# Products that nobody reads in TensorE's waits, and two ScalarE copies in another order

## What was changed

TensorE gets a function `keep_busy` that multiplies the identity by the first columns of the constants and writes to a PSUM bank whose content is not read afterwards. It is called between the steps, 1 to 9 products at a time, each time ahead of a wait. On ScalarE the copy of the adapter's input of group 3 (`down_in(3)`) and the last norm's evacuation of group 2 (`last_norm(2)`) change places; TensorE's own order of the two is kept.

```diff
+            def keep_busy(n, bank, width=BLK):
+
+                for _ in range(n):
+                    mm(ps[:, bank, 0:width], ident, consts[:, 0:width], start=True, stop=True)
+
...
+            pe.wait_ge(EV["x3"], 3)
+            keep_busy(1, 1)
             last_norm(2)
             down_in(3)
+            keep_busy(1, 1)
             down(3)
+            keep_busy(1, 1, D)
             expert(3)
+            keep_busy(1, 1, D)
             up(3)
             logits(0)
             rows(range(0, 2))
+            keep_busy(5, 1)
             last_norm(3)
             rows(range(2, 4))
+            keep_busy(4, 1)
             logits(1)
             rows(range(4, 8))
+            keep_busy(4, 1)
 
             pe.wait_ge(oh_done, 1)
...
                     if t % (NT // 2) == 0:
+                        keep_busy(1 if k + t else 9, 3)
                         pe.wait_ge(pick_done, 2 * k + t // (NT // 2) + 1)
...
+            keep_busy(9, 3)
             pe.wait_ge(route_done, 1)
...
             rows_in(0, 0)
+            keep_busy(1, 3)
             layer1(0, 0)
...
+            down_in(3)
             last_norm(2)
-            down_in(3)
             adapter(3)
```

## The program it belongs to

```python
x = x + ff                                            # end of the attention block
...
hidden = gelu(x @ down_W.T + down_b)                  # the adapter: 256 -> 64
hidden = hidden @ Wsel + bsel + domain_emb[idx]       # 64 -> 64
x = layernorm(hidden @ up_W.T + up_b + x) * ln_gamma + ln_beta
...
h = layernorm(x) * ln_g + ln_b                        # over features
h = (h - h.mean(1)) * rsqrt(h.var(1) + 1e-08)         # over the rows of a sequence
h = h * gamma[:, None, :] + beta[:, None, :]
probs = softmax(h_flat @ router_w)                    # 2048 rows x 8 experts
gates, idx = top_k(probs, 2)
...
hid = relu(einsum('nd,edf->nef', h_flat, exp_w1) + exp_b1)
eout = einsum('nef,efd->ned', hid, exp_w2) + exp_b2
return x + einsum('ned,ne->nd', eout, combine)
```

## Where the time went without the edit

| what | before |
|---|---|
| time, median of 3 runs (lowest to highest) | 1193.36 us (1190.99 to 1193.88) |
| profiled execution, its own time | 1190.65 us |
| its span | 1188.8 us |
| mean granted TensorE clock | 0.957 |
| PE busy | 1086.4 us, 91% |
| ACT busy | 773.4 us, 65% |
| DVE busy | 706.9 us, 59% |
| chain that ended last, PE's share | 81% |

### Profiler output for the unedited kernel

The page is one execution under the profiler, slowest core; times in us unless marked ns, Lnnn a source line. Parts: engine busy times, 40 slices in busy tenths (PEclk is TensorE's granted clock), DMA queues, the critical chain, the costliest instruction groups (busy, mean ns, idle before and its releaser), DMA issues.

```text
span 1188.8 us, 27899 instructions
## 1 busy us (share of the span) xinstructions
PE 1086.4 (91%) x10360; PEld 851.7 (72%) x10360; DVE 706.9 (59%) x1371; ACT 773.4 (65%) x1433; POOL 625.1 (53%) x470
## 2 busy tenths in 40 slices
PE   3888999999999999989999899998628999999995
PEld 3546777777776777767777567656528999999995
DVE  6635666666665666656663305346666778787872
ACT  3446888888887888868885232343216878787872
POOL 4837777778899777757773000000023545454533
PEclk9998999999999999999999999999558999999998
DMA  9498787899889897788871000010365787878752
GB/s 272 142 403 293 249 251 251 256 324 325 266 270 295 296 303 249 252 306 247 250 253 42 0 1 1 1 36 1 111 209 180 203 258 204 263 202 254 211 143 27
DMA packets 107234, 240.68 MB, mean 202 GB/s; under 512 B 14848, under 2 KB 55808, under 8 KB 107136
## 3 DMA queue, kind: packets, MB, share of 16 engines
q1 hardware_dynamic: 96032, 222.57, 56.9%
q0 software_dynamic: 11104, 16.71, 6.9%
HBM read 218.20 MB, written 18.94 MB: 199 GB/s over the span
## 4 chain that ended last, share of the span: by engine, by line
PE 81%; DVE 6%; DMA 4%; POOL 3%; ACT 3%; issue 2%; SPq 1%; POOLq 0%; DVEq 0%; ACTq 0%
PE ps L1006 22%; PE ps L779 20%; PE ps L723 10%; PE ps L712 7%; PE ps L878 5%; PE ps L705 4%; PE ps L885 3%; DMA k_parts<-arena_b 2%; POOL arena_b L536 1%; PE ps L854 1%; SPq L343 1%; PE ps L686 1%; PE ps L837 1%; DVE tail L1462 1%; PE ps L998 1%
## 5 line engine op out<-in xcount | busy, mean ns | idle before, releaser
L1420 DVE CUSTOM_DVE_ANT_0 arena_b<-ps,arena_b 128x1024 f32<-128x1024 f32 x256 | 304.1, 1223 | 159.8 <-PE ps L712 141.9
L1159 ACT ACTIVATE arena_pt<-ps 128x512 f32<-128x512 f32 x512 | 291.1, 594 | 98.9 <-PE ps L779 98.9
L779 PE MATMUL ps<-consts,arena_b 128*128 128x128 f32 x2048 | 286.4, 282 | 1.1 <-ACT arena_pt L1159 0.7
L536 POOL TENSOR_TENSOR arena_b<-arena_b,MN 128x1024 f32<-128x1024 f32 x128 | 274.0, 2140 | 13.9 <-DMA arena_b<-in_fside 12.4
L779 PEld LDWEIGHTS ps<-consts,arena_b 128*128 128x128 f32 x2048 | 220.4, 142 | 84.4 <-issue 73.8
L543 POOL TENSOR_SCALAR arena_b<-arena_b,rowmax 128x1024 f32<-128x1024 f32 x128 | 143.3, 1120 | 122.6 <-DVE rowmax L1420 122.2
L1143 ACT ACTIVATE arena_b<-arena_b,rowmax 128x512 f32<-128x512 f32 x256 | 183.5, 717 | 9.4 <-DVE rowmax L1420 9.3
L608 POOL DMA_INDIRECT out_rows<-ysb,ctxT x46 | 90.0, 1957 | 124.2 <-DVE ysb L1709 114.2
L723 PE MATMUL ps<-arena_pt,V 128*32 128x128 f32 x4096 | 138.3, 276 | 0.0
L723 PEld LDWEIGHTS ps<-arena_pt,V 128*32 128x32 f32 x4096 | 104.1, 109 | 45.9 <-issue 45.8
L593 POOL DMA_DIRECT2D out_rows<-arena_qk x1 | 0.8, 794 | 222.3 <-ACT arena_pt L1224 222.3
(11 more groups left out here) (235 smaller groups left out, 1763.0 us busy)
## 6 DMA issues: line engine op xcount, KB each, us to landing
arena_b<-in_fside SPq DMA_DIRECT2D x256, 512.0 KB, 4.7
arena_b<-in_e_w SPq DMA_DIRECT2D x46, 1024.0 KB, 6.4
q_parts<-arena_b SPq DMA_DIRECT2D x8, 512.0 KB, 6.9
k_parts<-arena_b SPq DMA_DIRECT2D x8, 512.0 KB, 8.8
QF<-q_parts SPq DMA_DIRECT2D x8, 512.0 KB, 6.9
QF<-k_parts SPq DMA_DIRECT2D x8, 512.0 KB, 10.4
QF<-q_parts SPq DMA_DIRECT2D x16, 256.0 KB, 5.2
QF<-k_parts SPq DMA_DIRECT2D x16, 256.0 KB, 5.3
```

Source lines behind the costliest of these rows:

```text
L536: tt(SC[:, j, :], SC[:, j, :], m.rearrange("p a k -> p (a k)"), ALU.add).then_inc(masked, 1)
L779: last = pe.transpose(ps[:, 4 + half, t * P:(t + 1) * P], SC[:, j, half * BLK + t * P:half * BLK + (t + 1) * P], ident)
L1159: go(PT[:, e, r, half * BLK:(half + 1) * BLK], ps[:, 4 + half, :], ACT.Exp, scale=-1.0).then_inc(exp_done, 1)
L1420: v.tensor_tensor_reduce(out=SC[:, j, :], in0=ps[:, 2 * (j % 2):2 * (j % 2) + 2, :].rearrange("p a k -> p (a k)"), in1=SC[:, j, :], scale= ...
```

## Expected

A dependence chain set by VectorE, ScalarE and a gather bounds the stretch, TensorE waiting at a fallen clock; gains sum to 9.6 us (about 1184), less 2 us for dips: 1186 us, range 1181.5 to 1191.

## On the chip

About level: a run takes 0.28% less time than it did.

| what | before | after |
|---|---|---|
| time, median (lowest to highest), 18 runs each | 1193.26 us (1190.13 to 1195.63) | 1189.94 us (1184.33 to 1192.66) |
| ratio, 95% interval | | 0.9972 (0.9962 to 0.9982) |
| profiled execution, its own time; span | 1190.65; 1188.8 us | 1190.11; 1188.2 us |
| mean granted TensorE clock | 0.957 | 0.971 |
| PE busy | 1086.4 us | 1107.5 us |

A forecast was written before the change was run, and what follows sets the result against it.

The forecast's parts named there:

- 9.6 us if the clock holds: Last feed-forward product to first expert: all gains summed with TensorE's clock held, 9.6 us, giving about 1184 us.
- 2 us taken off for dips: Narrow logits products may let the clock dip and leave fillers running past their wait: 2 us less gain.
- The first expert, forecast 2.4 us: First 24 expert products: 5.26 us before, 2.88 us at full clock, so 2.4 us won if the clock holds.
- The logits, forecast 3.4 us: Second logits, 7.01 us before: 3.4 us won if the clock holds.
- The lists, forecast as part of 3.6 us won by smaller products: List, count and transposing products and the adapter's last one, 8.6 us on the chain: about 3.6 us won together.
- The size of a filler, forecast 0.97 us: One 512-wide filler costs 0.97 us at full clock; nine fill 8.7 us of the 9.6 us wait before the lists.
- The five fillers ahead of the last norm: Stacks of four or five fillers were claimed to fit their waits at full clock, as the nine do.
- ScalarE's new order, forecast 0.2 us won: Copy done earlier on ScalarE: some 0.2 us won, both copies on one 2.4 us stretch, TensorE's transposes then binding.
- The rival, stacks of four, nine and nine overrunning at half clock by 3 to 7 us each: Clock falls despite fillers, these stacks overrun, no product gains: about 1204 us; slower by over 0.3% given 0.07.

## Review

### Why the prediction of the gain was too high

The direction held, and so did the mechanism at the first expert; ahead of it the clock did not hold, and less was won. The forecast was 7.4 us less: 9.6 us if the clock holds, and 2 us taken off for dips. Measured are 3.3 us, from 1193.26 to 1189.94 us, ratio 0.9972 (0.9962 to 0.9982). **The step that failed is the 2 us taken off for dips:** some 6 us of the 9.6 did not come. The clock was to be held, but for dips, from the last feed-forward product to the first expert. In each of the six traces that have the fillers ahead of the logits and the lists it fell ahead of or within the first logits and again within or right behind the second ones, and in five of the six in the lists too.

- **Main cause.** The gain is made by the last two calls, the nine fillers while the rows are gathered and the one ahead of the first expert. With these alone the kernel took 1190.29 us against 1192.82 us (0.9982, 0.9967 to 0.9996); with everything but these, 1192.72 us (0.9994, 0.9974 to 1.0014). All fillers up to the lists, with ScalarE's new order, thus win nothing that can be measured: what they give where the clock is up they take back where it is down.
- **The first expert, forecast 2.4 us:** 2.1 us. Its first 24 products went from 5.26 to 3.16 us. Right.
- **The logits, forecast 3.4 us:** 0.4 us in the profiled execution of the change (7.01 to 6.62 us), since the clock fell about half a microsecond after they began. In three other traces with fillers ahead of them they took 3.70 to 3.75 us. The size was right for a clock that holds; that it would hold through them was not.
- **The lists, forecast as part of 3.6 us won by smaller products:** 1.2 us lost from the count to their end (19.26 to 20.46 us). Once the clock is at 0.50, the filler between two groups takes 1.9 us and a group's products 1.5 us on the chain, 3.4 us together, where VectorE delivers a group in 2.2 us. So the filler itself became the wait. With eleven products ahead of the lists and six ahead of the logits the clock stayed at 1.00 in the traced execution, this stretch took 17.91 us, and the kernel 1185.95 us. The size of a filler, forecast 0.97 us, came out at 0.88 us: nine took 7.89 us and ended 1.9 us short of the work. But with eleven alone the clock still fell in the lists in the traced execution, so that pause is not the whole reason. Of the other terms of the 3.6 us, the count (1.24 to 0.73 us), the adapter's last product (2.40 to 1.99 us) and the transposes of the gathered rows (1.10 to 0.65 us) did shrink with the clock in the profiled execution.
- **The five fillers ahead of the last norm:** forecast to fit their wait. That wait was 2.44 us in the kernel before, and five are 4.8 us at the forecast's own price: they fit only if the first logits ahead of them run at full clock, and in no trace did these do so throughout. They ran about 1 us into the work behind them in the profiled execution, and made that stretch 2.8 us longer than before in three other traces, where the clock had fallen earlier. With two in place of five it was 0.2 us longer than before in a trace where the clock fell just as early, yet the kernel took 1189.83 us, no less than the change.
- **ScalarE's new order, forecast 0.2 us won:** 0.55 us lost, 21.78 us against 21.23 us for the adapter in each of the five traces with it. It was costed by its copies alone. Gelu needs a table load of 1.28 us, which before fell into the wait for the adapter's first product; with the last norm's copies behind the adapter's, it ends only 0.6 us after that product and holds Gelu up. With the old order put back alone the kernel took 1187.18 us.
- **Not forecast:** the next expert's 96 products, 13.26 to 11.77 us in the profiled execution, since the clock no longer fell ahead of them. In four of the six other changed kernels' traces it fell there as before (13.3 us).
- **The rival, stacks of four, nine and nine overrunning at half clock by 3 to 7 us each:** overrunning fillers did take much of the gain, but not these. The four ahead of the logits and the nine ahead of the lists ended 1.7 and 1.9 us early in the profiled execution; the five ahead of the last norm and the single ones between the groups of the lists were too long.

What stays open is what fixes the place at which the clock falls. From trace to trace it fell at another point of the same chain: ahead of or within the first logits, half a microsecond to four microseconds after the second logits began, early, late or not at all in the lists. No run here fixed the place. How much of the spread of the change's 18 times, 8.3 us, comes from that is not shown: 26 executions of the kernel before spread over 7.3 us, and in the eight traces the adapter's last product of group 2, ahead of all that changed, began anywhere between 804.1 and 807.0 us. The Trainium skill ("TensorE: Matmul & The Clock Gate", section "Part 1: The HAM clock gate") says that the number of slow products differs from run to run of one kernel. The change's 18 executions agree in that their mean granted clock lies between 0.969 and 0.978; no kernel was traced twice, so the 6.62, 6.64, 4.66 and 3.75 us for the same logits behind the same four fillers are of kernels that differ elsewhere.

### What to carry to other kernels

A filler that raises the clock pays where dense work follows at once, as the nine ahead of the expert products did; ahead of narrow products the clock may fall again, and a filler sized to its wait at full clock is then twice as long and becomes the wait. Size a stack by its trace for both levels, and by the wait as it is while the work ahead of it is still slow: five had 2.44 us. Put none between short steps that another engine paces unless it still fits at the low clock. Before moving an activation on ScalarE, look for the table load it carries: moving a copy can push the load out of a wait and onto the chain.

### What the runs showed that was not expected

TensorE was busy without a break and its granted clock still fell to 0.50: in the first logits of the change (busy 2.00 of 2.00 us, clock 0.80 in 832 to 834 us, then 0.50). With six fillers directly ahead of the second logits, so that TensorE had no pause from 846 to 855 us, it fell as the logits ended, 3.7 us after they began. Before the change the clock had risen to 1.00 at about 858 us, behind 10 us of logits and transposes, but the next TensorE work was 3.8 us away. When it came, in 861 to 863 us, the clock was at 0.63 on the mean, and the count's first product took as long as at half clock, 0.80 us against 0.49 us after the change.
